# Layer-3 mixer with three chains of states instead of two, and its read-outs moved from VectorE to TensorE and GpSimd

**Trace summary.** One profiled execution on the slowest core, in us unless ns is written; L12 is line 12 of the kernel. 1 busy time (PEld: TensorE's weight loads), 2 busy tenths in 40 slices (PEclk: granted clock), 3 DMA queues, 4 the chain that ended last, 5 costly groups with the idle time before them and its releaser, 6 DMA issues. The chain is left out here.

```text
span 906.1 us, 10148 instructions; the slowest of 8 cores (896.2 to 906.1 us)
## 1 busy us (share of the span) xinstructions
PE 557.5 (62%) x2687; PEld 303.5 (33%) x2687; DVE 648.8 (72%) x1931; ACT 427.5 (47%) x1080; POOL 291.4 (32%) x308
## 2 busy tenths in 40 slices
PE   4599769849444868899989766879930000000475
PEld 1467643228422323233333234346620000000164
DVE  4721346463468999999998954877649999998655
ACT  3343237613254635555565422555526666665022
POOL 1000000003006999999997810200016222200100
PEclk9889959959775999999999988878855555555655
DMA  8500050000027999899987600000000000000100
GB/s 267 160 13 1 15 172 1 1 1 1 0 77 170 211 218 185 207 204 183 205 187 155 117 1 1 0 1 1 1 1 1 1 0 1 0 1 0 47 1 13
DMA packets 27073, 63.95 MB, mean 71 GB/s; under 512 B 3708, under 2 KB 6664, under 8 KB 26888
## 3 DMA queue, kind: packets, MB, share of 16 engines
q1 hardware_dynamic: 27016, 63.30, 30.5%
HBM read 62.11 MB, written 0.79 MB: 69 GB/s over the span
## 5 line engine op out<-in xcount | busy, mean ns | idle before, releaser
L1542 POOL TENSOR_TENSOR L_W<-l2a_in_row,l2a_uT 128x512 f32<-128x512 f32 x128 | 161.6, 1296 | 38.5 <-DVEq L1718 38.3
L1760 DVE TENSOR_TENSOR_SCAN L_W<-psum,L_W 128x1024 f32<-128x1024 f32 (+1 forms) x82 | 147.2, 1813 | 14.0 <-ACT psum L1484 10.5
L2263 ACT ACTIVATE l3a_ring<-l3a_pre 128x32 f32<-128x32 f32 x512 | 105.7, 232 | 49.2 <-DVE l3a_pre L2312 49.2
L2312 DVE TENSOR_TENSOR_SCAN l3a_pre<-psum,l3a_ring 128x64 f32<-128x64 f32 x512 | 120.8, 278 | 4.7 <-POOL l3a_ring L2273 0.8
L1382 PE MATMUL psum<-l2a_products,ident 128*128 128x512 f32 x256 | 123.0, 604 | 0.0
L1484 ACT ACTIVATE psum<-l2a_deltaT,side_by_side 128x511 f32<-128x511 f32 x128 | 83.7, 683 | 64.8 <-DVE L_W L1760 64.7
L2249 PE MATMUL psum<-turned,l3a_xr 128*128 128x128 f32 x8 | 2.1, 441 | 157.2 <-DVE l3a_xr L2324 157.2
L1567 POOL TENSOR_TENSOR l2a_products<-L_W,l2a_out_row 128x512 f32<-128x512 f32 x51 | 65.5, 1284 | 21.5 <-DVE L_W L1760 19.9
L2273 POOL TENSOR_TENSOR l3a_ring<-l3a_x_in,side_by_side 128x256 f32<-128x256 f32 x64 | 39.2, 624 | 89.4 <-DVE l3a_pre L2312 78.2
L1382 PEld LDWEIGHTS psum<-l2a_products,ident 128*128 128x128 f32 x256 | 47.2, 192 | 43.4 <-issue 37.6
L1045 POOL CAST l1b_ones<-ones 128x128 bf16<-128x128 f32 x1 | 0.3, 289 | 182.6 <-SPq L954 182.6
(11 more groups left out here) (559 smaller groups left out, 1181.0 us busy)
## 6 DMA issues: line engine op xcount, KB each, us to landing
l2a_in_row<-l2a_row_store SPq DMA_DIRECT2D x64, 512.0 KB, 5.9
l2a_out_row<-l2a_row_store SPq DMA_DIRECT2D x51, 256.0 KB, 6.0
side_by_side<-in_side_by_side_dram SPq DMA_DIRECT2D x1, 2321.0 KB
L_W<-in_L_ffn_W_dram SPq DMA_DIRECT2D x1, 2048.0 KB
L_W<-in_L_ffn_wi_dram SPq DMA_DIRECT2D x1, 2048.0 KB, 9.7
l0a_wmod<-in_L_wmod_dram SPq DMA_DIRECT2D x4, 384.0 KB, 8.2
l3b_mask<-_ffn_attention_mask_dram SPq DMA_DIRECT2D x1, 1024.0 KB, 6.9
turned<-in_turned_dram SPq DMA_DIRECT2D x1, 512.0 KB, 7.1
```

Of the source, the lines that this page charges most:

```text
L1542: nc.gpsimd.tensor_tensor(inputs[:, n % INPUTS, :], in_row[:, p % LOADS_IN, n % 2, :], uT[:, :], ALU.mult)\
L1760: nc.vector.tensor_tensor_scan(state[p % STATES][:, rows, :].rearrange(both), decay[:, rows, :].rearrange(both), inputs[:, at + rows.start ...
L2263: nc.scalar.activation(ring[:, (t + 1) % RING, own, 0], pre[:, own, 1], ACT.Tanh).then_inc(step_done[c], 1)
L2312: nc.vector.tensor_tensor_scan(pre[:, own, :].rearrange(flat), decay[:, own, :].rearrange(flat), ring[:, t % RING, own, :].rearrange(flat) ...
```

**Timings so far.**

- time, median of 3 runs: 919.9 us (907.25 to 921.71)
- profiled execution: 907.91 us, its span on the slowest core 906.1 us
- the scans of the mixer, first to last start: 679.5 to 834.0 us
- VectorE busy from 710 to 740 us: 29.23 us of 30
- ScalarE busy in the same stretch: 20.55 us
- GpSimd busy in the same stretch: 7.50 us
- TensorE busy in the same stretch: 0.00 us, granted clock 0.50

**Task.**

```python
x_sub = x[:, ::2]
x_sub = x_sub * rsqrt(mean(x_sub ** 2, axis=-1) + EPS) * g_norm
x_proj, gate = split(einsum('bld,ed->ble', x_sub, w_in) + b_in)
c_sum = Cm.sum(axis=0)                       # 64 numbers
def step(h, xt):                             # h: B x 128 x 64
    h = tanh(h * A + xt[:, :, None] * Bm)
    y = h @ c_sum + Dv * xt
    return h, y
ys = scan(step, zeros, x_proj)               # 256 steps, one after another
out = einsum('bld,ed->ble', ys * silu(gate), w_out) + b_out
out = repeat(out, 2, axis=1)
```

**Modification.** The states are cut into three chains (22, 21 and 21 states) in place of two of 32, and the factors of the scans move from PSUM to SBUF. The ring has 128 slots in place of 64. The read-outs leave the steps of VectorE. For the slots 0 to 191, TensorE sums them in three pieces of 64 slots: 64 matmuls each, one for each state, with a diagonal 128x128 table of c_sum as weights, accumulated in one bank. The tables are made by GpSimd between the first drives, in the memory of expert weights that are no longer needed. For the last 65 slots GpSimd multiplies the states with c_sum, 8 slots at a time, and folds 64 products to 16; VectorE sums these 16 by one reduction per part. The wait for a new batch of drives stands ahead of the third chain of the step before.

```diff
--- before.py
+++ after.py
@@ -2193,9 +2193,12 @@
 
     S, HALF, EPS = 64, T // 2, 1e-6
 
-    CHAINS = 2
-
-    RING, BATCH = 64, 4
+    CHAINS = 3
+
+    RING, BATCH = 128, 4
+
+    PIECES, LATE, LATE_BATCH = ((0, 64), (64, 128), (128, 192)), 192, 8
+    TABLE_PART, EARLY = 4, 16
     w, cols = m.w, m.cols
 
     def col(name):
@@ -2215,21 +2218,35 @@
         pre_ready = [L.counter(f"pre_ready{c}") for c in range(CHAINS)]
         step_done = [L.counter(f"step_done{c}") for c in range(CHAINS)]
         out_in_ready, out_made = L.counter("out_in_ready"), L.counter("out_made")
+        c_sum_ready, table_made = L.counter("c_sum_ready"), L.counter("table_made")
+        piece_summed, weighed = L.counter("piece_summed"), L.counter("weighed")
         xr = sb("xr", [P, NT, P])
         ms = sb("ms", [P, NT])
         xs = sb("xs", [P, HALF])
         x_in, gate = sb("x_in", [P, HALF]), sb("gate", [P, HALF])
-        c_sum, scrap = sb("c_sum", [P, S]), sb("scrap", [P, 2, S])
+        c_sum = sb("c_sum", [P, S])
+
+        table_halves = (w['L0_W1'][:, :, :].rearrange("p e f -> p (e f)"), w['L0_W2'][:, :, :, :].rearrange("p e c k -> p (e c k)"))
+
+        def c_table(i, count=1):
+
+            half, at = divmod(i, S // 2)
+            return table_halves[half][:, at * P:(at + count) * P]
+
+        late = sb("late", [P, HALF - LATE + 1, S])
+        late_sum = sb("late_sum", [P, HALF - LATE + 1, S // 2])
 
         ring = sb("ring", [P, RING, S, 2])
 
-        pre = sb("pre", [P, S, 2])
+        decay, pre = sb("decay", [P, S, 2]), sb("pre", [P, S, 2])
         sums = sb("sums", [P, HALF])
         y = m.h
         bank = m.bank
-        decay = bank[5][:, 0:2 * S].rearrange("p (s two) -> p s two", two=2)
         flat = "p s two -> p (s two)"
-        chains = [slice(c * S // CHAINS, (c + 1) * S // CHAINS) for c in range(CHAINS)]
+        ends = [-(-c * S // CHAINS) for c in range(CHAINS + 1)]
+        chains = [slice(a, b) for a, b in zip(ends, ends[1:])]
+        read = bank[4]
+        late_parts = [(a, min(a + LATE_BATCH, HALF + 1)) for a in range(LATE, HALF + 1, LATE_BATCH)]
 
         with nc.Block() as block:
             @block.tensor
@@ -2244,6 +2261,14 @@
                 for k in range(2):
                     nc.tensor.matmul(bank[k][:, 0:HALF], m.wT[f'L3_in{k}'][:, :], xs[:, :], start=True, stop=True).then_inc(in_made, 1)
 
+                pe.wait_ge(table_made, S // TABLE_PART)
+                for k, (first, last) in enumerate(PIECES):
+                    for c in range(CHAINS):
+                        pe.wait_ge(step_done[c], last - 1)
+                    for i in range(S):
+                        ins = nc.tensor.matmul(read[:, first:last], c_table(i), ring[:, first % RING:first % RING + last - first, i, 0],
+                                               start=(i == 0), stop=(i == S - 1))
+                    ins.then_inc(piece_summed, 1)
                 pe.wait_ge(out_in_ready, 1)
                 for j in range(NT):
                     ins = nc.tensor.matmul(bank[3][:, j * P:(j + 1) * P], xr[:, j, :], m.wT['L3_out'][:, :], start=True, stop=True)
@@ -2258,6 +2283,9 @@
                 nc.scalar.activation(gate[:, :], bank[1][:, 0:HALF], ACT.Silu, bias=cols[:, ROW_BIN + 1:ROW_BIN + 2]).then_inc(gate_ready, 1)
 
                 for t in range(HALF):
+                    for k, (first, last) in enumerate(PIECES):
+                        if t + 1 == first + RING:
+                            act.wait_ge(piece_summed, k + 1)
                     for c, own in enumerate(chains):
                         act.wait_ge(pre_ready[c], t + 1)
                         nc.scalar.activation(ring[:, (t + 1) % RING, own, 0], pre[:, own, 1], ACT.Tanh).then_inc(step_done[c], 1)
@@ -2266,12 +2294,34 @@
             def _(pool):
                 nc.gpsimd.memset(ring[:, 0, :, 0], 0.0).then_inc(consts_ready, 1)
                 pool.wait_ge(x_in_ready, 1)
+                pool.wait_ge(c_sum_ready, 1)
                 for t in range(0, HALF, BATCH):
                     if t >= RING:
 
                         pool.wait_ge(pre_ready[CHAINS - 1], t - RING + BATCH)
                     nc.gpsimd.tensor_tensor(ring[:, t % RING:t % RING + BATCH, :, 1], bc(x_in[:, t:t + BATCH].unsqueeze(2), [P, BATCH, S]),
                                             bc(w['L3_Bm'][:, :].unsqueeze(1), [P, BATCH, S]), ALU.mult).then_inc(drive_ready, 1)
+                    i = t - EARLY
+                    if 0 <= i < S:
+                        part = slice(i, i + TABLE_PART)
+                        nc.gpsimd.tensor_tensor(c_table(i, TABLE_PART).rearrange("p (s c) -> p s c", c=P), bc(m.ident[:, :].unsqueeze(1), [P, TABLE_PART, P]),
+                                                bc(c_sum[:, part].unsqueeze(2), [P, TABLE_PART, P]), ALU.mult).then_inc(table_made, 1)
+                for a, b in late_parts:
+                    for c in range(CHAINS):
+                        pool.wait_ge(step_done[c], b - 1)
+                    first = a % RING
+                    rows = [slice(first, first + b - a)] if first + b - a <= RING else [slice(first, RING), slice(0, first + b - a - RING)]
+                    at = a - LATE
+                    for row in rows:
+                        n = row.stop - row.start
+                        nc.gpsimd.tensor_tensor(late[:, at:at + n, :], ring[:, row, :, 0], bc(c_sum[:, :].unsqueeze(1), [P, n, S]), ALU.mult)
+                        at += n
+                    at = slice(a - LATE, b - LATE)
+                    pool.drain()
+                    nc.gpsimd.tensor_tensor(late_sum[:, at, :], late[:, at, 0:S // 2], late[:, at, S // 2:], ALU.add)
+                    pool.drain()
+                    nc.gpsimd.tensor_tensor(late[:, at, 0:S // 4], late_sum[:, at, 0:S // 4], late_sum[:, at, S // 4:], ALU.add)\
+                        .then_inc(weighed, 1)
 
             @block.vector
             def _(dve):
@@ -2289,7 +2339,7 @@
                 dve.drain()
                 nc.vector.tensor_tensor(xr[:, :, :], m.h[:, :, :], bc(ms[:, :].unsqueeze(2), [P, NT, P]), ALU.mult).then_inc(xr_ready, 1)
                 dve.wait_ge(c_sum_made, 1)
-                nc.vector.tensor_copy(c_sum[:, :], bank[2][:, 0:S])
+                nc.vector.tensor_copy(c_sum[:, :], bank[2][:, 0:S]).then_inc(c_sum_ready, 1)
                 dve.wait_ge(xr_turned, 1)
                 every_second = bank[6][:, :].rearrange("p (t two) -> p t two", two=2)[:, :, 0]
                 nc.vector.tensor_scalar(xs[:, :], every_second, col('g_norm'), None, ALU.mult).then_inc(xs_ready, 1)
@@ -2298,24 +2348,29 @@
                 dve.drain()
                 dve.wait_ge(consts_ready, 1)
 
-                def read_out(t):
-
-                    nc.vector.scalar_tensor_tensor(out=scrap[:, t % 2, :], in0=ring[:, (t + 1) % RING, :, 0], scalar=1.0, in1=c_sum[:, :],
-                                                   op0=ALU.mult, op1=ALU.mult, accum_out=sums[:, t:t + 1])
-
+                def read_late(k):
+                    a, b = late_parts[k]
+                    dve.wait_ge(weighed, k + 1)
+                    nc.vector.reduce_sum(sums[:, a - 1:b - 1], late[:, a - LATE:b - LATE, 0:S // 4], axis=AX.X)
+
+                dve.wait_ge(drive_ready, 1)
                 for t in range(HALF):
-                    if t % BATCH == 0:
-                        dve.wait_ge(drive_ready, t // BATCH + 1)
                     for c, own in enumerate(chains):
+                        if c == CHAINS - 1 and (t + 1) % BATCH == 0 and t + 1 < HALF:
+                            dve.wait_ge(drive_ready, (t + 1) // BATCH + 1)
                         if t:
                             dve.wait_ge(step_done[c], t)
                         nc.vector.tensor_tensor_scan(pre[:, own, :].rearrange(flat), decay[:, own, :].rearrange(flat),
                                                      ring[:, t % RING, own, :].rearrange(flat), 0.0, ALU.mult, ALU.add).then_inc(pre_ready[c], 1)
-                    if t:
-                        read_out(t - 1)
-                for c in range(CHAINS):
-                    dve.wait_ge(step_done[c], HALF)
-                read_out(HALF - 1)
+                    for k, (a, b) in enumerate(late_parts):
+                        if t == b + 4:
+                            read_late(k)
+                    if t == HALF - 4:
+                        dve.wait_ge(piece_summed, len(PIECES))
+                        nc.vector.tensor_copy(sums[:, 0:LATE - 1], read[:, 1:LATE])
+                for k, (a, b) in enumerate(late_parts):
+                    if b + 4 >= HALF:
+                        read_late(k)
                 dve.wait_ge(gate_ready, 1)
                 dve.drain()
                 nc.vector.scalar_tensor_tensor(out=sums[:, :], in0=x_in[:, :], scalar=col('Dv'), in1=sums[:, :], op0=ALU.mult, op1=ALU.add)
```

**Forecast.** The recurrence was taken as the bound, limited by one chain's loop: 256 steps at 0.54 us take 138 us, so 155 - 138 - 5 = 12 us saved, up to 18. Expected 903 us (before less about 15), 8 in 10 between 889 and 912.

**After the run.** Change in run time: +3.0%.

The changed kernel took 941.38 us (median of 4 runs) against 920.07 us for the kernel before; the ratio of the two is 1.0297, with a 95% interval from 1.0168 to 1.0425. The ratio is taken without disturbed runs, such as one of the changed kernel with 980.37 us in which the cores of one die had a lower granted clock, so it isn't the quotient of the two medians. The changed kernel is slower, where 903 us was forecast; whether by more than 2% the interval leaves open. The two profiled executions lie 35 us apart (spans 906.1 and 940.8 us).

What follows compares the result with a forecast made beforehand.

Steps and rivals of the forecast that it cites:

- factors in SBUF may take a little more off: Layer 3 recurrence: scan factors moved to SBUF might shorten the 0.55 us loop slightly; the forecast went on with 0.54 us.
- a tanh that doesn't overlap: Rival on ScalarE: three tanh of 0.206 us make 0.62 us a step, 8 us slower, 928 us; no separate chance given.
- The step of 0.55 us: Loop of one chain in the recurrence: scan 0.246, hand-over 0.04, tanh 0.224, hand-over 0.04, becoming the limit.
- TensorE's pieces: Read-out matmuls on TensorE: 0.23 us each, a piece 15 us, piece 1 ending before step 127 needs its slots near 69 us.
- The tables: GpSimd's tables between the first drives: drives and tables 0.6 + 1.3 us per 4 steps, until about 45 us.
- A folding part: GpSimd's late parts of the read-out: 2.4 us per 8 steps, keeping up with the recurrence.
- Tail and reductions: End of the read-out: GpSimd's tail costs about 3.5 us, VectorE's inserted reductions about 1.5 us.
- 256 equal steps of 0.54 us: Whole recurrence: 256 steps take 138 us, against a span of the scans of 154.8 us before.
- a quicker scan: Scans of the recurrence: the saving could reach 18 us, in place of 12 us, if the scan were quicker.

**Why the prediction was wrong.**

- **The main cause.** The changed kernel is slower because the factors of the scans moved from PSUM to SBUF. A scan then reads both inputs from SBUF and waits for the end of the GpSimd operation that is running: scans of 42 and 44 elements took up to 1,309 ns where the median is 230. With the factors alone put back into PSUM, all work of GpSimd, TensorE and ScalarE unchanged, no scan took over 250 ns, the stretch from the first scan to the combination of the read-outs fell from 192.0 to 146.2 us, and the kernel took 899.57 us against 909.21 for the kernel before on the same chip. With the factors alone moved to SBUF in the kernel before, its scans took up to 737 ns, the stretch grew from 155.4 to 178.8 us, and it took 931.59 us, 2.6% more. The Trainium skill, "SBUF — State Buffer", section "Who interferes with whom", states this rule: a VectorE instruction with two SBUF inputs contends with a GpSimd instruction that reads SBUF, and the one that comes second is blocked until the other is through. By that rule every drive, table and folding operation holds back a scan, and the scans of this case agree, one scan per GpSimd operation for 32.7 us.

- **The step that failed** is the half sentence "factors in SBUF may take a little more off" in the forecast. It took the place of an operand for a matter of latency, and priced GpSimd's new work only against its own deadlines. In size: the scans lost 24.3 us beside the tables and the early drives, 10.9 us beside the later drives and 11.5 us beside the folding, VectorE's reductions included. And the latency itself gave nothing: the median scan took 230 ns from SBUF and 230 ns from PSUM. The rival that the prediction named, a tanh that doesn't overlap, played no part either.

- **The step of 0.55 us was right.** The forecast added scan, tanh and two hand-overs of one chain to 0.55 us a step (and went on with 0.54). The changed kernel ran at 0.183 us a scan, 0.55 us a step, where GpSimd was idle. With the factors in PSUM it ran 160 scans in 29.2 us (0.55 us a step) beside a GpSimd that was busy throughout. That the loop of one chain is the limit, and not VectorE's work, was shown with two chains and the read-outs off VectorE: the step stayed at 0.59 us with VectorE busy for 7.77 us of 10. So the read-outs off VectorE bring nothing by themselves. They make room for the third scan (with three chains VectorE was busy for 9.50 us of 10), and the shorter scan is what shortens the loop: from two chains to three the stretch fell from 159.7 to 146.2 us and the time from 913.01 to 899.57 us, both with the factors in PSUM.

- **Three tanh a step fit.** The danger that the forecast named was three tanh that don't overlap, at 0.206 us each. With the factors in PSUM, ScalarE ran 56 in 10 us, busy for 9.17 us: they started 0.18 us apart, and the danger didn't come.

- **TensorE's pieces took nearly twice the forecast, and it cost nothing.** A piece of 64 matmuls was put at 15 us, from 7.3 us for 32 matmuls of 63 columns. But those 32 are records of the trace, two for each of 16 matmuls in the kernel; the three pieces, 192 matmuls, stand there as 384 records. A piece took 27.5 us at a granted clock of 0.50. With the factors in PSUM the first piece looked like this:

```profile
716.84 27.54 PE L2270 MATMUL psum<-l3a_ring,L_W 128*128 128x64 f32 x128 [35.55 <-ACT l3a_ring L2292]
```

It started 35 us after the first scan, with the last of its 64 slots, and ended at 63 us; its slots were needed again near 70 us, and no tanh waited for a slot. The tables were ready 27 us after the first scan. The forecast had said 45, though its own prices, 20 drives of 0.6 us and 16 tables of 1.3, add up to 33, and a table took 1.04. A folding part took 2.8 us in place of 2.4 and still kept up with 8 steps.

- **Tail and reductions were right, the sum was not quite.** With the factors in PSUM it took 4.5 us from the last scan to the combination in place of 0.9, so the tail costs 3.6 us, against the 3.5 forecast. The steps with a reduction or the copy of TensorE's sums in them were longer by 1.5 us in all, as forecast. But the forecast counted 256 equal steps of 0.54 us, 138 us. By the starts in the trace three steps in four took 0.535 us and the fourth 0.60 (in the kernel before 0.59 and 0.66). The longer step is the one in which VectorE comes by its wait for the next drives, although it sat idle for drives only once, at the very start; that the wait itself costs this time was not tried. It makes about 3 us. So the first to the last scan took 141.7 us, and the saving was 155.4 - 146.2 = 9.2 us once the factors were in PSUM, where the sum had said 12. The forecast of 903 us lay 17 us under the kernel before and so leaned towards the 18 us of "a quicker scan", for which it had named the factors in SBUF.

**What to carry to other kernels.**

Before an operand of a VectorE instruction moves from PSUM to SBUF, look at what GpSimd does in that stretch. A small operation on a serial chain that loses its one PSUM input can wait there for a whole GpSimd operation, and the more work is handed to GpSimd, the worse. In the profile such a wait shows as no idle time: it lies inside the instruction, so compare minimum, median and maximum of its duration, and count instructions per stretch with the other engine busy and idle.

For a recurrence that alternates between two engines, find first whether the loop of one chain or the work of the engine sets the step. Here taking work off the engine gained nothing, while shorter pieces in more chains gained 0.05 us a step (159.7 to 146.2 us over 256 steps).

A price per instruction that is worked out from a line of the profile needs the number of instructions in the kernel's code: here the count of matmuls in the profile was twice that, and the price came out at half.

**What the runs showed that was not expected.**

In the kernel before, the read-out is a VectorE instruction with two inputs from SBUF, the ring and c_sum, and GpSimd makes its drives beside it. On the slowest core none of the 256 read-outs took more than 226 ns:

```profile
L2303 DVE SCALAR_TENSOR_TENSOR l3a_scrap<-l3a_ring,l3a_c_sum x256: 198/200/226, 680.5 to 834.6; 128x64 f32<-128x64 f32 x128
```

It looks as if a read-out were never held back. The starts tell another story. After the first microseconds each drive is released by a scan. It starts 0.16 us after one read-out, and the next read-out starts 0.49 us after the drive, shortly before the drive ends:

```profile
739.75 0.20 DVE L2303 SCALAR_TENSOR_TENSOR l3a_scrap<-l3a_ring,l3a_c_sum 128x64 f32<-128x64 f32 x1
...
739.91 0.62 POOL L2273 TENSOR_TENSOR l3a_ring<-l3a_x_in,side_by_side 128x256 f32<-128x256 f32 x1 [1.81 <-DVE l3a_pre L2312]
...
740.41 0.21 DVE L2303 SCALAR_TENSOR_TENSOR l3a_scrap<-l3a_ring,l3a_c_sum 128x64 f32<-128x64 f32 x1
```

In the first microseconds, where drives follow each other without a gap, the read-outs fell on the boundary between two drives, and there the drives became longer, up to 700 ns in place of 617:

```profile
L2273 POOL TENSOR_TENSOR l3a_ring<-l3a_x_in,side_by_side x64: 617/618/700, 678.8 to 795.6; 128x256 f32<-128x256 f32 x64
```

Where a drive got ahead, the read-out waited, in the kernel before as well. On core 1 of the same execution one started 0.03 us after a drive of 0.61 us and took 0.67 us:

```profile
674.55 0.61 POOL L2273 TENSOR_TENSOR l3a_ring<-l3a_x_in,side_by_side 128x256 f32<-128x256 f32 x1
674.58 0.67 DVE L2303 SCALAR_TENSOR_TENSOR l3a_scrap<-l3a_ring,l3a_c_sum 128x64 f32<-128x64 f32 x1
```

With the factors of the kernel before in SBUF, four read-outs started 0.11 us after a drive, and they took up to 589 ns:

```profile
L2302 DVE SCALAR_TENSOR_TENSOR l3a_scrap<-l3a_ring,l3a_c_sum x256: 191/199/589, 681.9 to 858.1; 128x64 f32<-128x64 f32 x128
```

```profile
681.76 0.62 POOL L2272 TENSOR_TENSOR l3a_ring<-l3a_x_in,side_by_side 128x256 f32<-128x256 f32 x1
681.87 0.59 DVE L2302 SCALAR_TENSOR_TENSOR l3a_scrap<-l3a_ring,l3a_c_sum 128x64 f32<-128x64 f32 x1
```

The long ones in both kernels ended 0.69 to 0.70 us after the start of the drive, whatever their own start. So the read-out is held back as the scans are, and the read-outs agree with the rule that the Trainium skill, "SBUF — State Buffer", states in "Who interferes with whom": the one that comes first goes through, the other waits. (With starts within 0.03 us of each other, either could be the first.) The kernel before lost almost nothing by it because read-outs and drives hardly met in time. A median that doesn't move, and even a maximum near it, doesn't show that an instruction can't be held back; its start beside the start of the other engine's instruction does.
